# A gather-and-sum stage over edges and the attention stage behind it, written as one loop

**Profile.** How to read it: one execution, slowest core, us unless ns; L and a number is a source line. 1 busy time by engine, 2 the same in 40 slices (tenths; PEclk the granted TensorE clock), 3 DMA queues, 4 the chain that set the end, 5 groups by cost and what they waited for, 6 DMA issues and landing times. The chain is left out here.

```text
span 6193.5 us, 96751 instructions
## 1 busy us (share of the span) xinstructions
PE 5310.3 (86%) x24446; PEld 4050.6 (65%) x24446; DVE 4117.4 (66%) x11541; ACT 2745.4 (44%) x4667; POOL 2564.9 (41%) x2652
## 2 busy tenths in 40 slices
PE   7998888756779999999999987588879975888798
PEld 6886666545668888888888876444448854444577
DVE  6878999732887777777777772277753322565566
ACT  5663333222335555555555552244447622444333
POOL 2223555456122333333333327677730076777100
PEclk7778999878999999999999998799999987999999
DMA  8991000056564444444444436588879865777799
GB/s 270 335 329 62 1 1 1 6 159 200 171 194 131 137 139 137 142 142 136 139 140 144 136 104 192 175 260 263 259 222 293 280 198 176 240 225 220 283 392 375
DMA packets 910028, 1147.02 MB, mean 185 GB/s; under 512 B 83012, under 2 KB 699890, under 8 KB 909942
## 3 DMA queue, kind: packets, MB, share of 16 engines
q1 hardware_dynamic: 493862, 595.62, 30.6%
q10 hardware_dynamic: 311232, 358.44, 16.6%
q0 software_dynamic: 104848, 192.04, 10.9%
HBM read 698.55 MB, written 514.00 MB: 196 GB/s over the span
## 5 line engine op out<-in xcount | busy, mean ns | idle before, releaser
L1726 POOL DMA_INDIRECT gi_a<-raw,all_dst_last x784 | 836.1, 1066 | 240.1 <-issue 234.7
L1328 POOL TENSOR_TENSOR gru_rstd<-gru_rstd,all_minus_half 128x4 f32<-128x4 f32 x98 | 102.5, 1046 | 1156.7 <-DVE gru_shift L1549 1156.7
L1038 PE MATMUL sg_total<-sg_msg,sg_same 128*128 128x256 f32 (+1 forms) x1176 | 375.0, 474 | 217.8 <-DMA sg_msg<-h,all_src_otherT 71.9
L1940 DVE TENSOR_TENSOR go_lin<-go_prod,go_wide 128x512 f32<-128x512 f32 x392 | 271.2, 692 | 378.7 <-PE go_prod L1925 374.3
L1319 POOL DMA_INDIRECT gru_c<-context,all_src_last x392 | 473.1, 1207 | 110.9 <-issue 105.1
L1829 DVE SCALAR_TENSOR_TENSOR gi_sum<-gi_a,gi_has,gi_r 128x256 f32<-128x256 f32 x784 | 328.5, 480 | 261.5 <-DMA gi_a<-raw,all_dst_last 247.4
L1443 ACT ACTIVATE gru_new<-gru_pre,gru_bias 128x512 f32<-128x512 f32 x196 | 142.0, 724 | 752.4 <-DVE gru_pre L1513 752.4
L1087 ACT COPY sg_out<-sg_total 128x256 f32<-128x256 f32 (+1 forms) x588 | 219.3, 373 | 556.2 <-PE sg_total L1038 540.0
L1038 PEld LDWEIGHTS sg_total<-sg_msg,sg_same 128*128 128x128 f32 x1176 | 258.3, 230 | 285.7 <-issue 213.9
L1901 ACT ACTIVATE go_aT<-go_yt,all_coef 128x512 f32<-128x512 f32 x392 | 296.4, 803 | 286.5 <-DMA go_yt<-yT 275.7
L1107 PEld LDWEIGHTS gi_turn<-all_ident,gi_sum 128*128 128x128 f32 x1568 | 178.1, 145 | 365.0 <-issue 303.4
(11 more groups left out here) (334 smaller groups left out, 14549.2 us busy)
## 6 DMA issues: line engine op xcount, KB each, us to landing
yT<-gi_y ACTq DMA_DIRECT2D x194, 512.0 KB
go_yt<-yT SPq DMA_DIRECT2D x194, 512.0 KB
raw<-sg_out SPq DMA_DIRECT2D x98, 512.0 KB
nrm_x<-in_x SPq DMA_DIRECT2D x97, 512.0 KB
h<-nrm_h ACTq DMA_DIRECT2D x97, 512.0 KB
hT<-nrm_hT SPq DMA_DIRECT2D x97, 512.0 KB
gru_hT<-hT SPq DMA_DIRECT2D x97, 512.0 KB
gru_x<-in_x SPq DMA_DIRECT2D x97, 512.0 KB
```

The costliest lines, as they stand in the source:

```text
L1038: pe.matmul(total[k][:, 0:W], same[s][:, k, :], msg[s][:, k, :], start=True, stop=True).then_inc(s_tot, 1)
L1726: pool.indirect_dma_start(a4[at.slot(4)][:, k, :], None, raw, bass.IndirectOffsetOnAxis(ap=edges.last[:, n:n + 1], axis=0), bounds_check=d ...
L1940: dve.tensor_tensor(lin[at.slot(2)][:, 2 * j:2 * j + 2, :], prod[at.slot(2)][j][:, :, :], wide[:, :, :], ALU.add).then_inc(s_lin, 1)
```

**Old kernel.**

| what | value |
|---|---|
| median of 3 runs (lowest to highest) | 6201.6 us (6192.29 to 6210.2) |
| the profiled execution | 6195.09 us, span 6193.5 us |
| PE, DVE, ACT, POOL busy over the span | 86%, 66%, 44%, 41% |
| 1284 to 1540 us, loop of the weighted sum | PE 178.35, DVE 76.14, ACT 73.32, POOL 186.22 us busy, PE clock 0.83 |
| 1540 to 1568 us, sums over the tiles and first load of the next stage | PE 2.89 us busy |
| 1568 to 1840 us, loop of the attention product | PE 224.01, DVE 247.70, ACT 104.72, POOL 39.18 us busy, PE clock 0.98 |

**Reference program.**

```python
e = jnp.exp(s - seg_max[src])
denom = jax.ops.segment_sum(e, src, num_segments=num_atom)
attn = e / (denom[src] + 1e-08)
h = atom[dst] @ W_att.T + b_att
h = _bn_eval(h, bn_t_g, bn_t_b, bn_t_m, bn_t_v)
context = jax.ops.segment_sum(attn * h, src, num_segments=num_atom)
context = jax.nn.elu(context)
```

**Change tried.** The two stages become one, `attend_phase`. In each step of its loop PE builds the key rows of group g+1, the totals of group g, the transposes of group g-1 and the products of group g-2; DVE, ACT and SP follow with lags of up to three and four groups. The copied totals stay in SBUF for the division; they are still stored to `raw`, but not loaded again by groups. The totals have two PSUM banks in place of four, the products two in place of four. Rows of segments that cross tiles come out of the loop with a part missing; behind the loop at most 98 x 2 such rows are summed, divided, multiplied and passed through elu once more, and scattered into `context`. `context` is stored from SP's queue and no longer from POOL's.

```diff
--- before.py
+++ after.py
+def attend_phase(nc, dm, C, edges, rows_in, raw, w_att, offset, ctx_dram):
...
+        keyrow = [sp.ps(f"keyrow{s}", [P, T, P]) for s in range(2)]
+        total = [sp.ps(f"total{k}", [P, 512]) for k in range(2)]
+        turn = [sp.ps(f"turn{c}", [P, ROWS]) for c in range(KC)]
+        prod = [sp.ps(f"prod{j}", [P, 2, D]) for j in range(2)]
...
+                for s in range(4):
+                    pool.wait_ge(s_raw[s], 16 * uses_of(EG, s, 4))
+                for h in range(2):
+                    pool.indirect_dma_start(heads[:, h, :], None, raw,
+                                            bass.IndirectOffsetOnAxis(ap=edges.first_end[0:TH, h:h + 1], axis=0)
+                                            ).then_inc(s_head, 16)
+                for s in range(4):
+                    pool.wait_ge(s_st[s], 16 * uses_of(EG, s, 4))
+                pool.wait_ge(s_out, EG + 1)
+                for h in range(2):
+                    pool.indirect_dma_start(ctx_dram, bass.IndirectOffsetOnAxis(ap=edges.first_end[0:TH, h:h + 1], axis=0),
+                                            out[EG % 4][0:TH, h, :], None).then_inc(s_back, 16)
+                pool.wait_ge(s_back, 32)
...
+                def totals(at):
+                    g, s = at.g, at.slot(4)
+                    pe.wait_ge(s_msg[s], 16 * T * (at.use(4) + 1))
+                    for k in range(T):
+                        pe.wait_ge(s_same, T * g + k + 1)
+                        if k >= 2 or not at.below(1):
+                            pe.wait_ge(s_evac, T * g + k - 1)
+                        pe.matmul(total[k % 2][:, 0:W], same[s][:, k, :], msg[s][:, k, :], start=True, stop=True).then_inc(s_tot, 1)
...
+                def products(at):
+                    pe.wait_ge(s_meanT, KC * at.g + KC)
+                    for j in range(T // 2):
+                        if not at.below(1):
+                            pe.wait_ge(s_lin, T * (at.g - 1) + 2 * j + 2)
+                        for k in (2 * j, 2 * j + 1):
+                            for c in range(KC):
+                                ins = pe.matmul(prod[j][:, k - 2 * j, :], meanT[at.slot(2)][:, c, k * P:(k + 1) * P],
+                                                w_att[:, c, :], start=c == 0, stop=c == KC - 1)
+                        ins.then_inc(s_prod, 1)
+
+                pe.wait_ge(s_one, 4 * T)
+                key_rows(At(0, 0, 4))
+                def step(at):
+                    if not at.last(EG):
+                        key_rows(at.shift(1))
+                    totals(at)
+                    if not at.below(1):
+                        turned(at.shift(-1))
+                    if not at.below(2):
+                        products(at.shift(-2))
+                over_all(pe, EG, step)
+                turned(end)
+                products(end.shift(-1))
...
+                for h in range(2):
+                    for h1 in range(h + 1):
+                        ins = pe.matmul(total[h][0:TH, 0:W], edges.joins[0:TH, h1, h, :], tails[:, h1, :],
+                                        start=h1 == 0, stop=h1 == h)
+                    ins.then_inc(s_carry, 1)
+                pe.wait_ge(s_mean, T * EG + 2)
+                pe.wait_ge(s_meanT, KC * EG)
+                for c in range(KC):
+                    for h in range(2):
+                        ins = pe.transpose(turn[c][:, h * P:h * P + TH], mean[EG % 2][0:TH, h, c * P:(c + 1) * P], C.ident[0:TH, 0:TH])
+                    ins.then_inc(s_turn, 1)
+                pe.wait_ge(s_meanT, KC * EG + KC)
+                pe.wait_ge(s_lin, T * EG)
+                for h in range(2):
+                    for c in range(KC):
+                        ins = pe.matmul(prod[h][0:TH, 0, :], meanT[EG % 2][:, c, h * P:h * P + TH], w_att[:, c, :],
+                                        start=c == 0, stop=c == KC - 1)
+                    ins.then_inc(s_prod, 1)
+
...
+                def step(at):
+                    if not (at.last(EG) or at.last(EG - 1)):
+                        take_keys(at.shift(2))
+                    if not at.last(EG):
+                        masks(at.shift(1))
+                    average(at)
+                    if not at.below(2):
+                        linear(at.shift(-2))
+                    if not at.below(3):
+                        finish(at.shift(-3))
+                over_all(dve, EG, step, lead=8, behind=2)
+                linear(end.shift(-1))
+                finish(end.shift(-2))
+                linear(end)
+                finish(end.shift(-1))
+                finish(end)
...
+                dve.wait_ge(s_head, 32)
+                dve.wait_ge(s_carry, 2)
+                s, s4 = EG % 2, EG % 4
+                for h in range(2):
+                    dve.tensor_tensor(heads[:, h, :], heads[:, h, :], total[h][0:TH, 0:W], ALU.add).then_inc(s_whole, 1)
...
+                for h in range(2):
+                    dve.tensor_scalar(mean[s][0:TH, h, :], heads[:, h, 0:D], inv[s][0:TH, h:h + 1], None, ALU.mult).then_inc(s_mean, 1)
+                dve.tensor_tensor(share[s4][0:TH, 0:2], heads[:, :, D], inv[s][0:TH, 0:2], ALU.mult).then_inc(s_share, 1)
...
+                dve.wait_ge(s_exp, EG + 1)
+                dve.wait_ge(s_st[s4], 16 * uses_of(EG, s4, 4))
+                dve.scalar_tensor_tensor(out=out[s4][0:TH, 0:2, :], in0=low[s][0:TH, 0:2, :], scalar=-1.0, in1=lin[s][0:TH, 0:2, :],
+                                         op0=ALU.add, op1=ALU.max).then_inc(s_out, 1)
...
+            @block.scalar
+            def _(act):
+                def evacuate(at):
+                    g, s = at.g, at.slot(4)
+                    if not at.below(4):
+                        act.wait_ge(s_raw[s], 16 * at.use(4))
+                        act.wait_ge(s_share, g - 3)
+                    for k in range(T):
+                        act.wait_ge(s_tot, T * g + k + 1)
+                        act.copy(raw4[s][:, k, :], total[k % 2][:, 0:W]).then_inc(s_evac, 1)
...
+                def exps(at):
+                    act.wait_ge(s_low, at.g + 1)
+                    act.activation(low[at.slot(2)][:, :, :], low[at.slot(2)][:, :, :], ACT.Exp).then_inc(s_exp, 1)
+
+                def step(at):
+                    evacuate(at)
+                    if not at.below(1):
+                        turned(at.shift(-1))
+                    if not at.below(2):
+                        exps(at.shift(-2))
+                over_all(act, EG, step)
+                turned(end)
+                exps(end.shift(-1))
+                exps(end)
+
+                for c in range(KC):
+                    act.wait_ge(s_turn, KC * EG + c + 1)
+                    for h in range(2):
+                        ins = act.copy(meanT[EG % 2][:, c, h * P:h * P + TH], turn[c][:, h * P:h * P + TH])
+                    ins.then_inc(s_meanT, 1)
+                act.wait_ge(s_low, EG + 1)
+                act.activation(low[EG % 2][0:TH, 0:2, :], low[EG % 2][0:TH, 0:2, :], ACT.Exp).then_inc(s_exp, 1)
...
+            @block.sync
+            def _(sync):
+                def rows_of(dram, g):
+                    return dram[bass.ds(g * ROWS, ROWS), :].rearrange("(k p) c -> p k c", p=P)
+
+                def store_out(at):
+                    wait_alone(sync, s_out, at.g + 1, s_held)
+                    sync.dma_start(rows_of(ctx_dram, at.g), out[at.slot(4)][:, :, :]).then_inc(s_st[at.slot(4)], 16)
+
+                def store(at):
+                    wait_alone(sync, s_evac, T * at.g + T, s_held)
+                    sync.dma_start(rows_of(raw, at.g), raw4[at.slot(4)][:, :, :]).then_inc(s_raw[at.slot(4)], 16)
+                    if not at.below(4):
+                        store_out(at.shift(-4))
+                over_all(sync, EG, store, lead=8)
+                for s in range(4):
+                    sync.wait_ge(s_raw[s], 16 * uses_of(EG, s, 4))
+                sync.dma_start(tails[:, :, :], raw.rearrange("(h p j) c -> p h j c", p=TH, j=P)[:, :, P - 1, :]).then_inc(s_tail, 16)
+                for d in (-3, -2, -1, 0):
+                    store_out(end.shift(d))
+                for s in range(4):
...
-def context_phase(nc, dm, C, edges, raw, w_att, offset, ctx_dram):
...
                       (l0["b_align"], l0["bn_a_g"], l0["bn_a_b"], l0["bn_a_m"], l0["bn_a_v"]), e_dram)
-        segment_phase(nc, dm, C, by_src, h, raw0, "sg0", weighted=True)
-        context_phase(nc, dm, C, by_src, raw0, w_att, offset, ctx_dram)
+        attend_phase(nc, dm, C, by_src, h, raw0, w_att, offset, ctx_dram)
         gru_phase(nc, dm, C, by_src, a["x"], hT, ctx_dram, w_ih_parts, w_hh_parts, l0["b_ih"], l0["b_hh"], x1, h1, sums)
```

More of the change, by code:

```diff
@@ L241, in _, with key_rows, turned, take_keys @@
                     link(dve.tensor_tensor(scaled[1][:, c, :], scaled_ps[:, c, :], factor[:, :], ALU.mult))
+def attend_phase(nc, dm, C, edges, rows_in, raw, w_att, offset, ctx_dram):
+    W = D + 1
+    TH = dm.TH
+    EG = dm.EG
```

(182 more changed lines are left out.)

**Effect.** Change in run time: -1.6%.

The joined kernel took 6102.09 us (median of 4 runs, 6100.9 to 6106.14) against 6201.68 us before (4 runs, 6192.29 to 6210.2): a ratio of 0.984 with a 95% interval of 0.9828 to 0.9851, 99.6 us less.

A forecast was written before the change was run, and what follows sets the result against it. A chain through ACT's exponential was to bound the joined loop: 9.2 us per group, 451 us, plus 9, 25 and 10 around it, 495 us for what took 556; 61 us less gave 6140 us, range 6090 to 6180.

The forecast's parts named there:

- the mechanism: Joined loop over 49 groups: pace no longer set by gathers, then DVE, but by whatever is largest once work overlaps.
- a chain: Joined loop, after a group's last product: the next group's third total waits for ACT's exponential; steps total 8.7 us.
- PE comes first: Joined loop, busy time per group: PE 8.3 us at mean clock 0.89, ahead of DVE 6.7 and POOL 4.7.
- The period of a group: Joined loop: 8.7 us of dependent steps plus an estimated 0.5 us, 9.2 us per group, or 451 us.
- an estimated 0.5 us for semaphores and some matmuls at the lower clock: Joined loop: allowance of 0.5 us per group added to the 8.7 us of steps.
- 9 us before the loop and 35 us behind it: Around the joined loop: 9 us until first message, 25 to drain and for recomputed rows, 10 for scatter and clean-up.
- The pause of 28 us between the stages: Between the two old stages: 28 us with PE busy for 2.89, claimed to go.
- the second load of the raw rows: Second load of raw rows in the separate stages: claimed to go, with no size of its own.
- The strongest way to the other side: Joined loop: PE, half at lower clock, needs 11.1 us per group, ending near 6235 us; slower had chance 0.04.
- The lower end: Joined loop: better overlap leaves PE at full clock, 7.4 us per group, up to 88 us below forecast; unlikely in full.

**Why the prediction was right, and where its size was off.**

The prediction gave 6140 us with a range of 6090 to 6180; the kernel took 6102.09 us. The direction and the mechanism held, the gain was 99.6 us, 1.6%, where 61 were forecast.

**The main cause.** Before, the first loop went at the pace at which POOL issues gathers: 1.25 us for each tile, 5.00 us for the four of a group, and a group took 5.01 us. The second loop took 5.27 us, with DVE busy 93.74 us of 100. Joined, a group takes 8.40 us in place of 10.28, 90 of the 102 us by which the stage shrank, because the gathers lie beside the attention's work. Three runs show that this is the cause. With the new end of the stage (rows of crossing segments recomputed behind the second loop) but the two loops left one behind the other, the kernel took 6205.57 us beside 6203.31 us before. With the gathers of all but four groups left out, the kernel before fell to 6085.0 us and the joined one only to 6097.39 us, with a loop of 403.1 us in place of 403.3. So the change hides the gathers and gains nothing else on balance: where there are none to hide, joining does not help.

**What sets the joined loop.** The prediction named a chain: products, half of the linear step, minimum, exponential, copy of a total, two totals, transposes. The trace shows these steps one behind the other in 8.57 us. With the exponential run one step later, and nothing else changed, a group took 7.32 us and the kernel 6042.53 us. That shows by experiment that the exponential ahead of the copies is a link of what sets the pace; the other links are read from the trace. The prediction also said "PE comes first" by busy time, which was right only as the next limit: PE was busy 84.85 us of 100 in the joined loop and 98.28 without the wait.

**The term that was mis-sized.** The period of a group was put at 9.2 us: 8.7 us by the rows and "an estimated 0.5 us for semaphores and some matmuls at the lower clock". It is 8.57 us in the middle of the loop and 8.40 us over the whole of it, since the first groups have less to do. Over 48 intervals (9.2 - 8.40) x 48 = 38 us. The added half microsecond wasn't there: the clock was 1.00 in the loop, and the steps overlap a little where one hands over to the next (the copy begins at 1509.41, 0.10 us before the exponential ends, and the next products at 1511.73, 0.16 us before the transposes end). That 38 us is also the distance between 6140 and 6102 is luck. The whole stage took 452.9 us where 495 were forecast, 42 us less: the forecast counted 49 periods where the measured loop has 48 intervals, which is 9 us more, the parts around the loop took 5.6 us longer than forecast, and what differs outside the stage makes up the rest.

**Outside the loop.** The prediction put 9 us before the loop and 35 us behind it, 44 in all, estimates for which it named no rows. Counted from the first key rows to the first store of raw totals, and from the last such store to the next stage, it was 11.4 and 38.2 us, 49.6 in all. The pause of 28 us between the stages did go, but the recomputed rows at the end took more than half of it back, so that 11.6 us were won outside the loops: with the two loops left apart, the new end won 11.5 us between them and cost 16.2 us behind them. That the second load of the raw rows goes brought no time of its own that a run shows.

**The strongest way to the other side** was PE, waiting over 1 us in each group, doing half of its work at the lower clock, which would have ended near 6235 us. PE's clock was 1.00 between 1300 and 1706 us, though it waited 1.37 us in a group. **The lower end**, 7.4 us per group at full clock, was taken to be unlikely, and this kernel didn't come to it; it lay one line of ACT's order away, as the 7.32 us show.

**What to carry to other kernels.**

Two stages of one core are worth joining when their limits lie on different engines: add up each engine's work per group, and then write down the chain that the new order makes, because that and not the largest sum set the pace here (8.57 us per group, of which PE was busy 84.85%, or 7.3 us). In a joined loop look at the engine that serves both halves in order: an operation that waits for the end of the step and stands ahead of a copy that frees a bank puts its wait into everybody's period, and moving it one step later was worth 60 us. To see what an overlap is worth before building it, take the hidden work out of the old kernel: without its gathers it lost 118 us, more than the 100 us that hiding them brought, because the joined loop has its own price.

**What the runs showed of the hardware.**

A gather of 128 rows of 1 KB kept POOL busy for 944 to 962 ns in the first loop of before (195 of its 196 gathers), with a gap of 0.30 us behind it; together that was the whole pace of the loop, while data moved at about 210 GB/s. Beside the attention's work, in the joined loop, the median was the same 946 ns.

PE's granted clock was lower in the loop with the longer waits. In the first loop of before PE was busy 68 to 71 us of 100 and waited 34 times for gathers, 2.1 us on average and up to 4.0; the mean was 0.85 to 0.88, a mixture of the levels of 1.2 and 2.4 GHz. In the same loop with the gathers of all but four groups left out it was 0.97 between 1300 and 1400 us, and 1.00 from 1320 us on, where PE was busy throughout. In the joined loop, busy 83 to 85 us of 100 with a wait of 1.37 us in a group, it was 1.00, or 2.4 GHz. Total waiting alone doesn't decide: from 1360 to 1370 us of before PE was busy only 5.74 us of 10, and the clock was 1.00. What decides between the levels isn't told by these runs.
